# A down projection by seven block products instead of eight, with its residual added by the store

## The chip, the cores and the metric

One Trainium2 chip, all eight cores, one program on each. The metric is device microseconds of the slowest core. A core computes 1024 of the 8192 token rows: cores 2b and 2b+1 share batch b and take alternate groups of 64 rows.

## The reference, cut to what matters

```python
x = x + _layernorm(attention(_layernorm(x), wq, wk, wv, wo))     # x: (4, 2048, 2048) f32, causal, 32 heads on 8 kv heads
def _dequant(wq, scale):
    return (wq.astype(jnp.float32) - 128.0) * scale[:, None]
g = jnp.einsum('bsh,ih->bsi', hidden_state, Wg)                  # hidden_state = _layernorm(x), I = 8192
u = jnp.einsum('bsh,ih->bsi', hidden_state, Wu)
h = jax.nn.silu(g) * u
return jnp.einsum('bsi,hi->bsh', h, Wd)                          # the down projection
x = x + _layernorm(ffn)
```

Weights of the feed-forward part come as int32 and become bf16 by the loading DMA; the zero point of 128 is taken off in SBUF, and the scales are applied to results.

## The kernel before, in words

**First stage (to about 190 us).** SyncE's queue loads 16 tiles of 128 tokens (`xb`, L386). They are normalised, transposed (the first five by TensorE, the others by transposing DMAs, `xt`, L367 to L374), and multiplied with the key and value weights (`k_mm` L612, `v_mm` L625). GpSimd's program loads key weights, value weights (L474, issued from 34.6 to 36.7 us), then copies each transposed tile's own half (`own`, L481 to L484); behind the copy of tile 10 it issues the load of the first query weight (`wq_load(0)`, L490). The first transposing DMA is issued at 65.0 us; each holds SyncE's queue for about 5.5 us, with an input load ahead of it. The query products follow (`q_mms`, L673).

**Attention and output projection**, then the second normalisation. The sum of input and attention (`x2`) goes to a DRAM scratch `x2scr` (L423).

**Gate and up (about 713 to 1464 us).** After four direct blocks there are `NGRP` = 62 groups of seven block products (L838, 56 matmuls each). ScalarE copies chains out of PSUM (L1051) and takes zero points off (L1043), GpSimd adds (`sums`, L554 to L560), VectorE forms weight sums in bf16 (`prep`, L1351 to L1356) and the last chains (`results`, L1364, L1366, L1376). The hidden result `h` is 64 blocks of 128 x 1024 in bf16. 40 stay in SBUF slots; the first 24 go to the scratch `hscr` and are read back when the down stage begins (L434, L440).

**Down (about 1464 to 1912 us).** For each quarter of 512 output columns, eight tiles of 128 tokens have a PSUM bank each, and 16 weight tiles of 128 x 2048 (four blocks of 128 hidden rows) pass through eight buffers (`down_load`, L563; zero point by VectorE, `wzd`, L1300). Behind the reading back of `h` the queue loads the scales (`dsc_b`, L443), and VectorE, which has its wait for them ahead of most zero points, stands 36.9 us. 2048 matmuls of 128x512 (L846) make the stage. VectorE reads each bank once a quarter, times the scale (`y_ev`, L1434), and takes statistics (L1438). In the last quarter the tiles finish one after another; each is normalised (ScalarE L1104, VectorE L1444), added to `x2`, which SyncE's queue reloads from `x2scr` (L450), and stored (L458).

Every engine runs its list in order and waits on semaphores (`e.wait_ge`) where the code says so; the order of work is that of the code.

## Time and profile before

| | us |
|---|---|
| median of 3 runs | 1925.24 |
| lowest and highest run | 1920.1, 1925.92 |
| span of the profiled execution, slowest core (core 1) | 1922.4 |
| span of the fastest core (core 0) | 1901.0 |
| TensorE busy, share of the span | 1829.8, 95% |
| VectorE, ScalarE, GpSimd busy | 1016.2, 933.0, 515.0 |

The profiled execution has no time of its own beside its spans: the 1922.4 us are from the first to the last instruction on core 1. Busy times are sums over instructions, and say nothing on which engine a stage waits for.

### The profile page before, as it was taken

The numbers are of one execution on the slowest core, as the hardware profiler recorded it, in microseconds if no ns is written. First come the engines' busy times: TensorE is split into PE (matmuls) and PEld (weight loads), VectorE is DVE, ScalarE is ACT, GpSimd is POOL, SyncE is SP. The second block draws the span as 40 slices with busy tenths as digits, with TensorE's granted clock in tenths as the row PEclk, the third lists the DMA queues.
The fourth block names the chain that finished last, engine by engine and source line by source line (L and its number), as shares of the span: only waits on it lengthen the run. The fifth ranks groups of instructions, "written<-read, shape, count | busy, mean of one in ns | idle before, by whom it ended". The sixth has DMA issues, their size and how long they took to land.

```text
span 1922.4 us, 28521 instructions; the slowest of 8 cores (1901.0 to 1922.4 us)
## 1 busy us (share of the span) xinstructions
PE 1829.8 (95%) x9444; PEld 897.0 (47%) x9444; DVE 1016.2 (53%) x1726; ACT 933.0 (49%) x1165; POOL 515.0 (27%) x737
## 2 busy tenths in 40 slices
PE   4959899999989999999999999999999999999997
PEld 2425666666534444444444444444444444444443
DVE  5865778887746785555555555555553131031316
ACT  3533588888882236666666666666661000000004
POOL 0001233333340004444444444444442000000000
PEclk9989999999999999999999999999999999999999
DMA  9895323334176645555554444444448644444466
GB/s 203 201 141 77 56 45 67 67 71 73 24 160 186 182 110 102 110 108 109 109 109 87 87 87 87 87 88 88 88 87 193 149 76 77 77 76 77 77 145 259
DMA packets 114623, 206.75 MB, mean 108 GB/s; under 512 B 77585, under 2 KB 77969, under 8 KB 105905
## 3 DMA queue, kind: packets, MB, share of 16 engines
q0 software_dynamic: 30880, 121.71, 36.8%
q1 hardware_dynamic: 83602, 83.22, 16.3%
q8 instruction: 80, 1.31, 0.3%
q14 instruction: 61, 0.50, 0.1%
HBM read 285.13 MB, written 23.07 MB: 160 GB/s over the span
## 4 chain that ended last, share of the span: by engine, by line
PE 85%; DMA 6%; ACT 3%; DVE 3%; issue 2%; SPq 0%; POOL 0%; ACTq 0%; DVEq 0%; POOLq 0%
PE ps L838 39%; PE ps L846 20%; PE ps L756 6%; PE ps L716 6%; PE ps L736 5%; PE ps L673 4%; PE ps L625 2%; ACT slab L996 2%; DMA slab<-dsc 2%; DMA slab<-slab 2%; PE ps L612 2%; DMA slab<-wk_p 1%; DMA slab<-xb 1%; PE ps L783 0%; PE ps L791 0%
## 5 line engine op out<-in xcount | busy, mean ns | idle before, releaser
L838 PE MATMUL ps<-slab 128*128 128x512 bf16 x3472 | 749.9, 379 | 1.6 <-ACT slab L1051 1.6
L838 PEld LDWEIGHTS ps<-slab 128*128 128x128 bf16 x3472 | 339.5, 98 | 411.8 <-issue 2.6
L846 PE MATMUL ps<-slab 128*128 128x512 bf16 x2048 | 444.2, 380 | 3.8 <-DVE slab L1300 3.8
L846 PEld LDWEIGHTS ps<-slab 128*128 128x128 bf16 x2048 | 200.6, 98 | 247.2 <-issue 7.0
L1051 ACT COPY slab<-ps 128x512 f32<-128x512 f32 x310 | 181.3, 585 | 258.0 <-PE ps L838 257.1
L996 ACT ACTIVATE slab<-ps 128x1024 bf16<-128x1024 f32 (+1 forms) x288 | 274.5, 976 | 41.7 <-PE ps L716 37.9
L910 ACT ACTIVATE lnt<-mv,epsv 128x1 f32<-128x1 f32 x40 | 11.9, 298 | 506.4 <-DVE negm L1474 427.5
L1043 ACT ACTIVATE slab<-slab,qt 128x2048 bf16<-128x2048 bf16 x124 | 241.4, 1996 | 12.8 <-DMA slab<-wg_p 7.7
L513 POOL TENSOR_TENSOR slab<-slab,mask_s 128x128 bf16<-128x128 bf16 (+1 forms) x320 | 120.9, 388 | 266.7 <-ACT slab L996 265.3
L1300 DVE TENSOR_SCALAR slab<-slab 128x2048 bf16<-128x2048 bf16 x68 | 45.2, 690 | 272.2 <-DMA slab<-wd_p 235.3
L1364 DVE TENSOR_TENSOR slab<-ps,slab 128x512 f32<-128x512 f32 x62 | 42.9, 692 | 267.1 <-PE ps L838 257.7
L716 PE MATMUL ps<-slab 65*128 65x512 bf16 (+7 forms) x768 | 165.9, 317 | 17.3 <-ACT slab L996 16.8
L736 PE MATMUL ps<-slab 128*128 128x512 bf16 (+7 forms) x768 | 165.0, 316 | 1.4 <-POOL slab L513 1.2
L673 PE MATMUL ps<-slab 128*128 128x256 bf16 x1024 | 148.7, 274 | 4.6 <-DVE qt L1159 4.6
L554 POOL TENSOR_TENSOR slab<-slab 128x512 f32<-128x512 f32 x62 | 105.3, 1699 | 163.3 <-ACT slab L1051 163.2
L563 POOL DMA_DIRECT2D slab<-wd_p x64 | 36.1, 565 | 362.6 <-PE ps L846 357.0
L673 PEld LDWEIGHTS ps<-slab 128*128 128x128 bf16 x1024 | 94.2, 98 | 40.8 <-issue 5.8
L1267 DVE RECIPROCAL slab<-ps 64x512 f32<-64x512 f32 x32 | 107.4, 3355 | 8.2 <-PE ps L736 7.1
L756 PE MATMUL ps<-slab 128*128 128x512 bf16 x512 | 110.7, 379 | 0.0
L557 POOL TENSOR_TENSOR slab<-slab 128x512 f32<-128x512 f32 x62 | 78.3, 1263 | 113.1 <-ACT slab L1051 113.1
L716 PEld LDWEIGHTS ps<-slab 65*128 65x128 bf16 x768 | 69.0, 98 | 60.4 <-issue 36.9
L736 PEld LDWEIGHTS ps<-slab 128*128 128x128 bf16 x768 | 66.4, 97 | 53.8 <-issue 3.3
(113 smaller groups left out, 1593.7 us busy)
## 6 DMA issues: line engine op xcount, KB each, us to landing
slab<-wg_p POOLq DMA_DIRECT2D x64, 512.0 KB, 6.9
slab<-wu_p POOLq DMA_DIRECT2D x64, 512.0 KB, 7.0
slab<-wd_p POOLq DMA_DIRECT2D x64, 512.0 KB, 5.2
slab<-xb SPq DMA_DIRECT2D x16, 1024.0 KB, 7.1
slab<-wq_p POOLq DMA_DIRECT2D x8, 1024.0 KB, 8.1
slab<-xown SPq DMA_DIRECT2D x8, 1024.0 KB, 7.3
x2scr<-slab SPq DMA_DIRECT2D x8, 1024.0 KB, 4.8
slab<-x2scr SPq DMA_DIRECT2D x8, 1024.0 KB, 14.8
```

The source lines that it names most:

```text
L513: ins = e.tensor_tensor(out=view, in0=view, in1=c.mask_s[:, None, :].broadcast_to((128, n, 64)), op=OP.mult)
L554: own.inc(e.tensor_tensor(out=cp[3], in0=cp[3], in1=cp[4], op=OP.add))
L673: ins = e.matmul(bank(c, q_bank(g, p))[:, 0:256], c.xown_t[:, dm * 1024 + p * 128:dm * 1024 + (p + 1) * 128], c.wq[g % 2][:, dm * 256:(dm ...
L716: ins = e.matmul(bank(c, 2 * (i % 2) + b)[:, off:off + n], c.kT[:, g * 2048 + cc * 128:g * 2048 + (cc + 1) * 128], c.qT[g % 2][:, at:at + ...
L736: ins = e.matmul(bank(c, 4 + ch)[:, q0 - ch * 512:q0 - ch * 512 + n], c.v[:, vcol:vcol + 128], c.p[i % PS][:, b * 512 + off:b * 512 + off ...
L756: return e.matmul(bank(c, (p * 4 + j) % 6), c.attT[:, dm * 1024 + p * 128:dm * 1024 + (p + 1) * 128], c.wo[j][:, dm * 512:(dm + 1) * 512], ...
L838: ins = e.matmul(bank(c, chain_bank(n, name)), weight(n, wn)[:, k * 128:(k + 1) * 128], tokens(tn, k), start=(k == 0 and m not in AFTER), ...
L846: return e.matmul(bank(c, DBANK[tt]), hdown(c, ib)[:, tt * 128:(tt + 1) * 128], c.wd[(hq * 16 + i) % DS][:, ic * 512:(ic + 1) * 512], star ...
L996: e.activation(out=c.p[i % PS][:, c0:c1], in_=bank(c, 2 * (i % 2), 2)[:, c0:c1], func=ACT.Exp, bias=0.0, scale=1.0).then_inc(s.exp_done, 1)
L1043: e.activation(out=w, in_=w, func=ACT.Identity, bias=c.zpv, scale=1.0).then_inc(s.w_z, 1)
L1051: e.copy(out=c.cp[n % 2][m], in_=bank(c, chain_bank(n, PRODUCTS[m][0]))).then_inc(s.copied, 1)
L1267: own.inc(e.reciprocal(out=c.rden[nr:nr + 64, 0:512], in_=bank(c, 4)[dr:dr + 64, :]))
```

## The change

The 1024 tokens (two halves of 512), the hidden rows (in units `u` of 2 x 512) and the output columns (in halves `j` of 2 x 512) form 2 x 2 blocks, and each pass (j, u) computes its four block products' sum with seven products instead of eight. Weight sums T1 to T4 and token sums S1 to S4 are formed by VectorE, in bf16, 128 x 2048 each: four T for each of 16 weight passes, four S for each of 8 units. Zero points come off on ScalarE, save for the first and the last weight, where VectorE takes them.

A period `g` covers two tiles of 128 tokens of each half (one in the last four periods, where two units add up in PSUM): seven products of 8 matmuls. TensorE's order in a period is product 1, 5, product 4 of the period before, 6, 3, 2, 7. There are 28 periods of full width and 4 of half. Products chain in PSUM: X holds 1, then +6, +7, +4; Z holds 5, then +3; Y holds 2. After each link the chain is read into an f32 accumulator in SBUF. VectorE has five readings (s1 after product 1, s4 after 4, s2 after 6, z2 after 3, y after 2), each adding PSUM to SBUF in one instruction. ScalarE reads the other two (z1 after 5, s3 after 7) into a staging buffer, and GpSimd adds them to the accumulator (two f32 inputs in SBUF, 128x1024). Down weights are loaded by GpSimd's queue, four at a time, at the start of every second period.

`h` needs other places: all 40 first blocks go to `hscr` (`NSP` 10 for 6), and SyncE's queue reads units 3 to 7 back during the stage. `x2` is written to `out` itself in the attention part; the reload is gone, and each finished tile is added to `out` in DRAM by the storing DMA (`accum_op`, issued by GpSimd). The scales' load is split in two and comes in the last periods; scaling is done per tile on GpSimd (columns 0 to 1023) and VectorE (1024 to 2047), and the last tile is normalised by VectorE. Finally the first query weight is loaded directly behind the value weights. The core of the diff:

```diff
+def chain(c, g, name):
+    b = {"X": 2 * (g % 2), "Y": 4, "Z": 6}[name]
+    return bank(c, b, width(g))
+DOWN = {1: ("X", "A11", "B11"), 2: ("Y", "A12", "B21"), 3: ("Z", "S4", "B22"), 4: ("X", "A22", "T4"),
+        5: ("Z", "S1", "T1"), 6: ("X", "S2", "T2"), 7: ("X", "S3", "T3")}
...
+PASSES = [(0, [0]), (1, [0]), (0, [1]), (1, [1]), (0, [2]), (1, [2]), (0, [3]), (1, [3]),
+          (0, [4]), (1, [4]), (0, [5]), (1, [5]), (0, [6]), (0, [7]), (1, [6, 7])]
+LASTP = NPASS - 1
+WEIGHTS = [(j, u) for j, us in PASSES for u in us]
+PERIODS = [(i, ap) for i in range(LASTP) for ap in range(2)] + [(LASTP, a) for a in range(4)]
+FIRST_LAST = 2 * LASTP
+def width(g):
+    return 1 if g >= FIRST_LAST else 2
+def fresh(g):
+    return PERIODS[g][0] < 2
...
-    e.wait_ge(s.prod, 7 * NGRP)
-    for k in range(NSP):
-        e.wait_ge(s.hs_st[k], 16)
-        e.dma_start(out=c.hback[:, k * 4096:(k + 1) * 4096], in_=c.hscr[k]).then_inc(s.hr_in, 16)
...
+    for u in range(3, 8):
+        e.wait_ge(s.dn4, 4 * (u - 3) + 4)
+        for k in range(2):
+            e.wait_ge(s.hs_st[2 * CHUNK[u] + k], 16)
+            e.dma_start(out=c.raw[u % 3][:, k * 4096:(k + 1) * 4096],
+                        in_=c.hscr[2 * CHUNK[u] + k]).then_inc(s.h_in[u % 2], 16)
+    e.wait_ge(s.dn7, FIRST_LAST)
+    e.dma_start(out=c.dsc_b[0], in_=c.dsc[:, 0:1024].partition_broadcast(128)).then_inc(s.dq_in[0], 16)
...
+    wq_load(0)
     for t in range(NK, NX):
         own(t)
-        if t == 10:
-            wq_load(0)
...
+    def add(g, name):
+        if not staged(g, name):
+            return
+        n = STAGE[(g, name)]
+        e.wait_ge(s.rd_act, ACT_READ[(g, name)])
+        if name == "s3" and not fresh(g):
+            e.wait_ge(s.pool_add, STAGE[(g, "z1")] + 1)
+        into = target(c, g, "C22")
+        e.tensor_tensor(out=into, in0=into, in1=c.stage[n % 2][:, 0:512 * width(g)], op=OP.add).then_inc(s.pool_add, 1)
+    def scale(t):
+        for q in range(2):
+            e.tensor_tensor(out=acc(c, q, t), in0=acc(c, q, t), in1=c.dsc_b[0][:, q * 512:(q + 1) * 512],
+                            op=OP.mult).then_inc(s.y_pool, 1)
+    def accumulate(n):
+        t = TILES[n]
+        e.wait_ge(s.y_fin, n + 1)
+        e.wait_ge(s.x2_st[t % 2], 16 * 4)
+        nq = 4 if t < 4 else 3
+        e.dma_start(out=c.out[t * 128:(t + 1) * 128, 0:nq * 512].rearrange("p (q r) -> p q r", q=nq),
+                    in_=c.acc.rearrange("p (u r) -> p u r", r=512)[:, t:t + 8 * nq - 7:8],
+                    accum_op=OP.add).then_inc(s.out_st, 16)
+        if t >= 4:
+            e.dma_start(out=c.out[t * 128:(t + 1) * 128, 1536:2048], in_=acc(c, 3, t),
+                        accum_op=OP.add).then_inc(s.out_st, 16)
+    for g in range(NG2):
+        i, a = PERIODS[g]
+        if i >= 1 and a == 0 and i + 1 < NW - 1:
+            e.wait_ge(s.dn7, 2 * i)
+            for name in BLOCKS:
+                down_load(i + 1, name)
+        if i == 12 and a == 1:
+            e.wait_ge(s.dn4, 24)
+            for name in BLOCKS:
+                down_load(NW - 1, name)
+        k = g - FIRST_LAST
+        add(g, "z1")
+        if k == 3:
+            scale(SCALED[6])
+        if k == 0:
+            e.wait_ge(s.dq_in[0], 16)
...
+        if 0 <= k < 3:
+            scale(SCALED[2 * k])
+            if k == 2:
+                accumulate(0)
+            scale(SCALED[2 * k + 1])
+        if k == 3:
+            scale(SCALED[7])
+            accumulate(1)
+        add(g, "s3")
+    for n in range(2, NP):
+        accumulate(n)
...
-    def d_mm(hq, tt, i, ic):
-        ib = 4 * ICG[i] + ic
-        return e.matmul(bank(c, DBANK[tt]), hdown(c, ib)[:, tt * 128:(tt + 1) * 128],
-                        c.wd[(hq * 16 + i) % DS][:, ic * 512:(ic + 1) * 512],
...
+                for k in range(4):
+                    t = a * n + h
+                    ins = e.matmul(dst[:, h * 512:(h + 1) * 512],
+                                   token_block(c, u, an)[:, k, t * 128:(t + 1) * 128],
+                                   weight_block(c, m, bn)[:, k * 512:(k + 1) * 512],
...
+    def p4(g):
+        e.wait_ge(s.rd_act, ACT_READ[(g, "s3")])
+        m = PERIODS[g][0] + len(PASSES[PERIODS[g][0]][1])
+        e.wait_ge(s.t_rdy, 4 * m)
+        product(g, 4).then_inc(s.dn4, 1)
...
+        product(g, 1).then_inc(s.dn1, 1)
+        e.wait_ge(s.t_rdy, 4 * m + 1)
+        e.wait_ge(s.s_rdy, 4 * u + 1)
+        if g >= 1:
+            e.wait_ge(s.rd_z2, g)
+        product(g, 5).then_inc(s.dn5, 1)
+        if g >= 1:
+            p4(g - 1)
+        e.wait_ge(s.t_rdy, 4 * m + 2)
+        e.wait_ge(s.s_rdy, 4 * u + 2)
+        e.wait_ge(s.rd_s1, g + 1)
+        product(g, 6).then_inc(s.dn6, 1)
+        if g < NG2 - 1:
+            e.wait_ge(s.s_rdy, 4 * u + 4)
+            e.wait_ge(s.rd_act, ACT_READ[(g, "z1")])
+            product(g, 3).then_inc(s.dn3, 1)
+            if g >= 1:
+                e.wait_ge(s.rd_y, g)
+            product(g, 2).then_inc(s.dn2, 1)
+            e.wait_ge(s.t_rdy, 4 * m + 3)
+            e.wait_ge(s.s_rdy, 4 * u + 3)
+            e.wait_ge(s.rd_s2, g + 1)
+            product(g, 7).then_inc(s.dn7, 1)
...
+    def read(g, name):
+        x, done = {"z1": ("Z", s.dn5), "s3": ("X", s.dn7)}[name]
+        e.wait_ge(done, g + 1)
+        if staged(g, name):
+            n = STAGE[(g, name)]
+            if n >= 2:
+                e.wait_ge(s.pool_add, n - 1)
+            into = c.stage[n % 2][:, 0:512 * width(g)]
+        else:
+            into = target(c, g, "C22")
+        e.copy(out=into, in_=chain(c, g, x)).then_inc(s.rd_act, 1)
...
+        if k == 0:
+            _preload_set(c, e, [ACT.Exp, ACT.Ln])
+        read(g, "z1")
+        if m < NW - 1 and a == 0:
+            zero_d(m, "B11")
+            zero_d(m, "T3")
+        if m < NW - 1 and a == 1:
+            zero_d(m, "B21")
+        if k == 1:
+            final(0)
+        if k == 2:
+            final(1)
+            final(2)
+        if k == 3:
+            final(3)
+        read(g, "s3")
+        if m < NW - 1 and a == 0:
+            zero_d(m, "B22")
...
+        if name == "T1":
+            ins = e.tensor_tensor(out=w("T1"), in0=w("T3"), in1=w("B11"), op=OP.subtract)
+        elif name == "T2":
+            e.wait_ge(s.t_rdy, 4 * m + 1)
+            ins = e.tensor_tensor(out=w("T2"), in0=w("B22"), in1=w("T1"), op=OP.subtract)
+        elif name == "T3":
+            ins = e.tensor_tensor(out=w("T3"), in0=w("B22"), in1=w("T3"), op=OP.subtract)
+        else:
+            e.wait_ge(s.t_rdy, 4 * m + 2)
+            ins = e.tensor_tensor(out=w("T4"), in0=w("B21"), in1=w("T2"), op=OP.subtract)
+        ins.then_inc(s.t_rdy, 1)
...
+        if n == NGRP - 2:
+            e.wait_ge(s.prod, 7 * (NGRP - 2))
+            for name in ("S1", "S2", "S3", "S4"):
+                s_sum(0, name)
+        if n == NGRP - 1:
+            for name in BLOCKS:
+                zero_d(0, name)
+            for name in ("T1", "T2", "T3", "T4"):
+                t_sum(0, name)
...
-    def y_ev(hq, tt):
-        e.wait_ge(s.y_mm, hq * 8 + tt + 1)
-        e.tensor_tensor(out=c.y[tt][:, hq * 512:(hq + 1) * 512], in0=bank(c, DBANK[tt]),
-                        in1=c.dsc_b[:, hq * 512:(hq + 1) * 512], op=OP.mult).then_inc(s.y_ev, 1)
...
+    def read(g, name):
+        x, done, block, sem = {"s1": ("X", s.dn1, "C11", s.rd_s1), "s2": ("X", s.dn6, "C12", s.rd_s2),
+                               "z2": ("Z", s.dn3, "C12", s.rd_z2), "y": ("Y", s.dn2, "C11", s.rd_y),
+                               "s4": ("X", s.dn4, "C21", s.rd_s4)}[name]
+        e.wait_ge(done, g + 1)
...
+        into = target(c, g, block)
+        if fresh(g) and name in ("s1", "s2", "s4"):
+            ins = e.tensor_copy(out=into, in_=chain(c, g, x))
+        else:
+            ins = e.tensor_tensor(out=into, in0=chain(c, g, x), in1=into, op=OP.add)
+        ins.then_inc(sem, 1)
...
+    def early(t):
+        e.wait_ge(s.y_pool, 2 * SCALED.index(t) + 2)
+        for q in range(2):
+            stats(t, q)
+    def late(t, qs=(2, 3)):
+        for q in qs:
+            scaled(t, q)
+        for q in qs:
+            e.wait_ge(s.y_dve, c.n_dve)
+            stats(t, q)
...
+        u = 7 if g == 24 else (g + 2) // 4 if g % 4 == 2 and g < 24 else None
+        read(g, "s1")
+        if u:
+            for name in ("S1", "S2", "S3"):
+                s_sum(u, name)
+        if g == FIRST_LAST - 2:
+            for name in BLOCKS:
+                zero_d(NW - 1, name)
+        if a == 1 and k < 0:
+            for name in ("T1", "T2", "T3"):
+                t_sum(i + 1, name)
+        if k == 0:
+            t_sum(NW - 1, "T3")
+            t_sum(NW - 1, "T4")
+        if g >= 1:
+            read(g - 1, "s4")
+        if k == 1:
+            early(0)
+            finish(0)
+            early(4)
+        if k == 2:
+            early(1)
+            finish(1)
+            late(4)
+            finish(4)
+            early(5)
+        if k == 3:
+            early(2)
+            finish(2)
+            late(5)
+            finish(5)
+        read(g, "s2")
+        read(g, "z2")
+        if k == 3:
+            early(6)
+            late(6)
+            finish(6)
+        read(g, "y")
+        if u:
+            s_sum(u, "S4")
+        if a == 1 and k < 0:
+            t_sum(i + 1, "T4")
+        if k == -1:
+            t_sum(NW - 1, "T1")
+            t_sum(NW - 1, "T2")
+        if 0 <= k < 3:
+            late(k)
+    late(7, (3,))
+    early(7)
+    read(NG2 - 1, "s4")
+    late(7, (2,))
+    finish(7)
+    early(3)
+    late(3)
+    finish(3)
     e.wait_ge(s.y_rstd, NP)
...
-    y_half(NP - 1, 0).then_inc(s.out_add, 1)
+    k = (NP - 1) % 2
+    part = c.acc.rearrange("p (u r) -> p u r", r=512)[:, 3:28:8]
+    e.tensor_scalar(out=part, in0=part, scalar1=c.mv[:, 2 * k:2 * k + 1], scalar2=c.rstd[:, k:k + 1],
+                    op0=OP.subtract, op1=OP.mult).then_inc(s.y_fin, 1)
```

## Rows read from the trace of the kernel before

**Rows 1.** The page's chain that ended last: shares by engine

```profile
PE 85%; DMA 6%; ACT 3%; DVE 3%; issue 2%; SPq 0%; POOL 0%; ACTq 0%; DVEq 0%; POOLq 0%
```

**Rows 2.** Cores: span, mean granted TensorE clock

```profile
core 0: 1901.0 us, clock 0.993
core 1: 1922.4 us, clock 0.989
...
core 4: 1921.2 us, clock 0.988
```

**Rows 3.** Waits of TensorE, 60 to 200 us (total, times, longest): cores 0, 1, 4

```profile
PE ps L612 <- DMA slab<-slab: 6.4, 2, 6.2
...
PE ps L612 <- DMA slab<-slab: 21.0, 1, 21.0
...
PE ps L612 <- DMA slab<-slab: 17.3, 1, 17.3
```

**Rows 4.** Core 1: timeline (start, us) about that wait; the load's time to landing

```profile
116.32 0.53 POOL L479 DMA_DIRECT2D slab<-wq_p  x1
...
145.53 4.90 PE L612 MATMUL ps<-slab 128*128 128x512 bf16 x16 [21.00 <-DMA slab<-slab]
...
slab<-wq_p POOLq DMA_DIRECT2D x1, 1024.0 KB, 32.4
```

**Rows 5.** Window: busy of PE, PEld, DVE, ACT, POOL; clock, DMA share, GB/s

```profile
50.00:60.00 10.00, 9.82 (x61) 4.66 (x59) 8.96 (x23) 3.09 (x6) 0.00 (x0) 1.00 0.96 296
```

**Rows 6.** Groups by line (busy us, mean ns); one line's durations min/median/max; landing

```profile
L846 PE MATMUL ps<-slab 128*128 128x512 bf16 x2048 | 444.2, 380 | 3.8 <-DVE slab L1300 3.8
...
L1364 DVE TENSOR_TENSOR slab<-ps,slab 128x512 f32<-128x512 f32 x62 | 42.9, 692 | 267.1 <-PE ps L838 257.7 <-POOL slab L557 6.1 <-POOL slab L560 3.3
...
L1438 DVE BATCH_NORM_STATS2 qt<-slab 128x6 f32<-128x512 bf16 x32 | 20.1, 683 | 1.1
...
L1043 ACT ACTIVATE slab<-slab,qt 128x2048 bf16<-128x2048 bf16 x124 | 241.4, 1996 | 12.8 <-DMA slab<-wg_p 7.7 <-DMA slab<-wu_p 5.1
...
L1051 ACT COPY slab<-ps 128x512 f32<-128x512 f32 x310 | 181.3, 585 | 258.0 <-PE ps L838 257.1 <-issue 0.8
...
L557 POOL TENSOR_TENSOR slab<-slab 128x512 f32<-128x512 f32 x62 | 78.3, 1263 | 113.1 <-ACT slab L1051 113.1
...
L1351 DVE TENSOR_TENSOR slab<-slab 128x1024 bf16<-128x1024 bf16 x62 | 42.7, 688 | 18.7 <-ACT slab L1043 18.7
...
L1406 DVE TENSOR_TENSOR slab<-slab 128x4096 bf16<-128x4096 bf16 x1 | 2.3, 2281 | 0.0
...
L1315 DVE TENSOR_SCALAR slab<-slab,mv,rstd 128x2048 f32<-128x2048 f32 x8 | 10.8, 1347 | 6.3 <-ACT rstd L913 6.3
...
L1355 DVE TENSOR_TENSOR slab<-slab x62: 692/1570/1809, 706.5 to 1445.5; 128x1024 bf16<-128x1024 bf16 x62
...
slab<-wd_p POOLq DMA_DIRECT2D x64, 512.0 KB, 5.2
```

**Rows 7.** Timeline about 1445 us: GpSimd's addition and VectorE's sum

```profile
1444.45 2.10 POOL L554 TENSOR_TENSOR slab<-slab 128x512 f32<-128x512 f32 x1 [2.10 <-ACT slab L1051]
...
1445.52 1.57 DVE L1355 TENSOR_TENSOR slab<-slab 128x1024 bf16<-128x1024 bf16 x1
```

**Rows 8.** Timeline about 1464 us: the down stage begins

```profile
1464.18 2.10 PE L846 MATMUL ps<-slab 128*128 128x512 bf16 x9
1464.45 0.69 DVE L1366 TENSOR_TENSOR slab<-ps,slab 128x512 f32<-128x512 f32 x1 [1.03 <-PE ps L838]
```

**Rows 9.** Timeline: last stretch of matmuls; window about its start (columns as rows 5)

```profile
1861.11 51.06 PE L846 MATMUL ps<-slab 128*128 128x512 bf16 x228 [2.22 <-DVE slab L1300]
...
1860.00:1865.00 5.00, 3.89 (x11) 1.53 (x12) 2.50 (x5) 0.21 (x1) 0.00 (x0) 0.67 0.61 144
```

**Rows 10.** Timeline: last addition; stores, 512 KB each, median us to landing

```profile
1916.82 1.28 DVE L1444 SCALAR_TENSOR_TENSOR slab<-slab,rstd 128x1024 f32<-128x1024 bf16 x1 [0.27 <-ACT slab L1104]
...
out<-slab SPq DMA_DIRECT2D x16, 512.0 KB, 3.0
```

More of the change, by code:

```diff
@@ new lines, in product @@
+    def product(g, name):
+        i, a = PERIODS[g]
+        which, an, bn = DOWN[name]
+        us = PASSES[i][1]
+        dst = chain(c, g, which)
+        n = width(g)
+        for h in range(n):
+            for x, u in enumerate(us):
+                m = i + x
+                for k in range(4):
[3 more added lines that the diff above has]
+                                   weight_block(c, m, bn)[:, k * 512:(k + 1) * 512],
+                                   start=(x == 0 and k == 0 and name in (1, 2, 5)),
+                                   stop=(x == len(us) - 1 and k == 3), skip_group_check=True)
+        return ins
@@ L1111, in dve_program @@
+    for n in range(4, NP):
+        final(n)
 def dve_program(c, e):
```

347 lines of the change are left out of this document (199 added, 148 removed).

## The prediction

> **What bounds the kernel now.** The chain that ended last comes first. TensorE holds 85% of it [rows 1]. A matmul less is therefore time less, if nothing slower takes its place. Next come the spans of the cores, because the metric is the slowest one. They spread over 21 us (1901.0 on core 0, 1922.4 on core 1) although all do the same work [rows 2]. The waits of TensorE between 60 and 200 us explain the spread: one wait for a transposing DMA takes 6.4 us on core 0, 17.3 on core 4 and 21.0 on core 1 [rows 3]. The timeline shows what lies beside it. The query weight's load is issued at 116.32, lands 32.4 us later, and TensorE resumes at 145.53 [rows 4]. In the down stage the groups of instructions give TensorE 444.2 us for 2048 matmuls, 0.2169 us each [rows 6]. Its only waits there are short.
>
> **Terms of the sum, against the span of 1922.4 us.**
>
> **1. Matmuls.** Eight block products become seven in each of 16 weight passes: 16 x 7 x 16 = 1792 matmuls for 2048. The 256 that go are worth 256 x 0.2169 = **-55.5 us**. No product changes its shape, so the rate stays.
>
> **2. Query weight.** The load moves from behind GpSimd's sixth copy to directly behind the values' weights. GpSimd issues it at about 37 us and no transposing DMA is under way until about 65. Taking each core's own wait out of its span gives 1894.6 (core 0), 1901.4 (core 1) and 1903.9 (core 4): the slowest becomes core 4, and the gain is 18.5. The restart adds to it, since 16 matmuls took 4.90 us there. I take **-20 us**. Bounds: 0, if the transposes are slow for another reason, and -23, all that core 1 lost. The cost at the new place: the DMA engines are 0.96 busy from 50 to 60 us [rows 5], so inputs 5 to 7 may land some us later. Work on values covers that; 3 us if it does not.
>
> **3. Entry of the stage.** Before, the down product started at 1464.18, ahead of VectorE's last addition for the gate and up stage (1464.45, 0.69 us) [rows 8]. Now it waits for that addition: 1464.45 + 0.69 + 0.15 - 1464.18 = 1.1 us at least. VectorE has also eight more bf16 sums, 1.2 us each, and four short additions in the last two groups, ahead of it in order: at most 5. I take **+3 us**.
>
> **4. Steady periods.** A period is 7 products of 8 matmuls, 12.15 us, a product 1.735. Prices: a VectorE bf16 sum costs 0.688 us for 1024 elements and 2.281 for 4096, so 0.52 ns an element and 0.16 fixed, and one of 2048 costs 1.22. Its PSUM reading was 0.692 for 512; 1024 lie between 0.69 and 1.38, and with the same fixed part it is 1.23. ScalarE reads 512 in 0.585, so 1024 in about 1.0, and takes the zero point off 2048 in 1.996. GpSimd adds 512 in 1.263; the added 1024 lie between 1.26 and 2.53, and I take 2.3 [rows 6].
>
> VectorE's load is 5 x 1.2 = 6 us in a plain period and 11 in one with four weight sums (14 of them, the odd periods) or four token sums (7 of them). The order decides more than the load. Product 7 adds to the bank from which reading s2 must be finished, and is due at 6 x 1.735 = 10.4. VectorE's list to there in a period with weight sums: s1 from 2.0 to 3.2, three sums to 7.0, s4 to 8.2, s2 to 9.4. The margin is 0.9 us.
>
> Into it comes GpSimd. A GpSimd addition began at 1444.45 and took 2.10 us instead of 1.26, as VectorE was in bf16 sums; VectorE's next sum, started at 1445.52, ended at 1447.09, 0.54 after GpSimd's end [rows 7]. That form has a median of 1.570 us where its twin takes 0.688 [rows 6]. Each of the two engines stood behind the other's whole instruction. The Trainium skill (SBUF — State Buffer, Who interferes with whom) says the same: a VectorE instruction with two SBUF inputs and a GpSimd one that reads SBUF share a read interface, and the first blocks the other for its whole length. Read as 0.9 us a meeting, as the twin's row has it, 14 periods with two meetings would lose 14 x (1.8 - 0.9) = 13 us; by the rule a meeting costs up to GpSimd's whole instruction, and two lose 14 x (4.6 - 0.9) = 52.
>
> Here GpSimd's additions are 2.3 long. The addition of s3 runs from 1.4 to 3.7 and holds the first sum 0.5 us. That of z1 is ready at 4.9, when the first sum ends, and the second has to wait for the first's result: GpSimd slips in and costs 2.3. Together 2.8, less the margin: 1.9 us of waiting for product 7. ScalarE shifts this. Four loads are issued at 3.7 us of an even period. The first lands 5.2 later [rows 6]; the others follow at 3.0, which is what a load holds the DMA engines. The second zero point is off at 13.9, s3 is read at 15.0 and its addition runs from 3.0 to 5.3 of the odd period: then both additions are in the way and 3.5 are lost. If VectorE is first by a tenth, only one is (1.4). I take 1.8 for each of 14 odd periods: **+25 us**. Bounds: 0, if the additions fall into gaps, and 14 x 3.7 = 52. Periods with token sums lose nothing by the same count: there GpSimd issues its four loads between its two additions.
>
> A long wait costs more than itself. After a wait of 2.22 us at 1861.11 the granted clock was 0.67 of full between 1860 and 1865, the lower level (1.2 GHz) for part of it, and 11 matmuls took 3.89 us instead of 2.39 [rows 9]. That is 1.5 us more for a wait of this length, up to 14 x 1.5 = 21; I keep it for the range, as most waits should stay below.
>
> **5. The end.** In the last four periods readings have half the width (0.61 behind one another, 0.69 alone). VectorE's list: 21 readings of about 0.6 to 1.2, together 13 us; two weight sums, 2.4; for each of eight tiles four statistics (0.683 [rows 6]), two scalings (0.69) and the finish (0.7), 4.6 a tile or 37. That is 52 us beside 48.6 of TensorE. VectorE enters it some 6 late, since the period before holds six weight sums instead of four, and TensorE waits there about 2 for the first sum of the last weight. GpSimd's own scalings have two inputs in SBUF too and cost VectorE's about 4, and it idles about 5 for products whose readings are due. The last tile adds a logarithm, an exponential and one pass of 2048 elements (1.347 [rows 6]), 2.3 together. That is 6 + 52 + 4 + 5 + 2.3 = 69, about 21 us after TensorE would have ended unhindered. Then a GpSimd-issued store of 1 MB that adds in DRAM. The nearest rows are 3.0 us for a plain half of it and 5.2 for a GpSimd-issued load [rows 10]; it reads and writes, and another tile's store is just ahead. Bounds 5 and 12; I take 8 with the issue. From the unhindered end of TensorE to the end of the span: 29 us. Before, TensorE ended at 1912.17 and the last addition at 1918.10 [rows 9, 10], and the span at 1922.4: 10.2. So **+19 us**, between +9 and +32. The reloading of 8 MB of residual goes, but it was hidden under matmuls and gives nothing; likewise the 36.9 us in which VectorE waited for the scales' load.
>
> Sum: -55.5 - 20 + 3 + 25 + 19 = -28.5, a span of 1893.9. The span of before lies 2.8 below the median of the runs (1922.4 against 1925.2; the runs go from 1920.1 to 1925.9), so I expect a median of 1897.
>
> **The rivals.**
> *VectorE keeps pace.* GpSimd's additions fall beside readings, which they did not hold up (0.692 whatever ran), and the odd periods take 12.15. For it: load is 11 of 12.15. Against it: the 0.9 margin. The time is 1897 - 25 = 1872.
> *The lock decides (slower than before).* In every odd period both additions get ahead of VectorE's sums, and each wait drops the clock: 14 x 3.7 = 52 and 21 for the clock instead of 25 give 1897 + 27 + 21 = 1945. It passes the time of before once stage waits cost 25 + 28 = 53 us, 3.8 for an odd period, clock included. For it: the median of 1.570. Against it: the order of arrival has to be bad each time. The skill's rule above speaks for this one.
> *The load's move gives nothing.* The transposes are slow beside input loads too, and the wait stays: 1897 + 20 = 1917. Against it: earlier transposes took 5.5 us beside such loads.
> *The end is dearer.* Storing with addition runs at a fraction of a plain store's rate, and eight of them queue: another 13 to 20 us, 1910 to 1917.
>
> **Chances.** The forecast (1882 to 1910) 0.45; VectorE keeps pace 0.22; the lock decides 0.13; the load's move gives nothing 0.10; the end is dearer 0.10. A change of 0.3% (6 us, so 1919.5 to 1931) is about what a measurement of this kernel can tell from none. Faster: 0.45 + 0.22 and most of the last two, 0.79. Same: 0.08, from the upper parts of these and the lower part of the lock. Slower: 0.13. The range from 1866 (VectorE keeps pace and the end costs the least) to 1930 leaves out the lock case and little else.
>
> **What would show it.** The down product's line with 1792 matmuls and about 389 us. No wait over 7 us of TensorE for a transposing DMA on any core, and spans within some 8 us of each other. In the down stage, waits of TensorE for the VectorE reading of PSUM, of 1 to 4 us, about once in 24 us. GpSimd's additions of 1024 elements at more than their shortest duration, and VectorE's 2048-element sums between 1.2 and 3.5 us. VectorE busy nearly without a gap in the last 50 us, and some 28 us between the last matmul's unhindered place and the end. The prediction is wrong if waits fall on ScalarE's readings instead (loads landing later than I have them), if the sums are dearer than 1.22, or if the slowest core still carries the wait for a transpose.

## The result, and the profile after

The changed kernel takes 1981.0 us against 1925.6 for the kernel before on the same chip: 1.0284 times as long, 95% interval 1.0259 to 1.0308. The forecast was 1897. Its profiled execution spans 1974.2 us on core 1, where the kernel before has 1922.4. (Times and ratios leave out executions that ran at a lowered clock on one die or both, one of four here; of old_wq below only two remain, and it has no ratio.)

First the page's chain, to be held against [rows 1], and the cores, against [rows 2].

```profile
PE 77%; DVE 6%; DMA 6%; issue 4%; ACT 4%; POOL 1%; DVEq 0%; ACTq 0%; POOLq 0%; SPq 0%
```

```profile
core 0: 1957.4 us, clock 0.976
core 1: 1974.2 us, clock 0.971
...
core 4: 1973.6 us, clock 0.974
```

TensorE's share fell from 85% to 77%, and other engines came onto the chain. Next the groups of the down stage (busy us, mean ns, then the idle time and its releasers), against [rows 6]:

```profile
L1005 PE MATMUL ps<-slab 128*128 128x512 bf16 x1792 | 418.0, 396 | 70.2 <-DVE slab L1730 45.5 <-ACT slab L1290 17.8 <-DVE slab L1667 3.5
...
L1730 DVE TENSOR_TENSOR slab<-ps,slab 128x1024 f32<-128x1024 f32 x128 | 152.7, 1219 | 50.1 <-PE ps L1005 47.7
...
L682 POOL TENSOR_TENSOR slab<-slab 128x1024 f32<-128x1024 f32 x52 | 129.4, 2488 | 261.4 <-ACT slab L1290 261.4
...
L1277 ACT ACTIVATE slab<-slab,qt 128x2048 bf16<-128x2048 bf16 x56 | 112.0, 2003 | 98.4 <-DMA slab<-wd_p 98.4
```

L1730 is VectorE's reading of PSUM, L1290 ScalarE's, L682 GpSimd's addition and L1277 the zero point. The 1792 matmuls would take 388.7 us at the rate of before, and took 418.0; and 70.2 us of waiting stand where 3.8 stood. Two windows over the same 390 us, of before and of after, show the same (columns as [rows 5]: 0.216 us a matmul at a clock of 1.00, and 0.231 at 0.95):

```profile
1470.00:1860.00 390.00, 387.32 (x1794) 175.24 (x1792) 69.03 (x105) 0.00 (x0) 31.16 (x56) 1.00 0.51 95
```

```profile
1470.00:1860.00 390.00, 338.05 (x1464) 145.49 (x1462) 304.85 (x214) 153.28 (x104) 154.16 (x106) 0.95 0.47 103
```

The balance of the two profiled spans on core 1, with what the prediction had:

| part | measured, us | predicted |
|---|---|---|
| 256 matmuls fewer | -55.5 | -55.5 |
| head (stage starts at 1450.24 for 1464.18, less the entry) | -16.9 | -20 |
| wait at the stage's entry | +3.0 | +3 |
| other waits of TensorE, steady periods (53.4, less 3.8 of before) | +49.6 | +25 |
| matmuls slower than 0.2169 us (418.0 - 388.7) | +29.3 | 0, up to 21 in the range |
| waits of TensorE in the last four periods (3.5 + 5.9 + 4.4) | +13.8 | in the +19 |
| from the last matmul to VectorE's last instruction (11.2 for 5.9) | +5.3 | in the +19 |
| from there to the end of the span (27.5 for 4.3) | +23.2 | in the +19 |
| sum | +51.8 | -28.5 |

Of the 29.3 us of slower matmuls, 21.2 fall in the steady periods, 1.7 behind the wait at the entry and 6.4 in the last four periods (each stretch of matmuls in the timeline against 0.2169 us a matmul).

**Where the waits come from.** The timeline of core 1 shows one period with weight sums, and ahead of it one with token sums (start, us, instruction, [idle before]). L1688, L1691 and L1693 are S1 to S3, L1667, L1670 and L1672 are T1 to T3:

```profile
1598.43 2.17 POOL L649 DMA_DIRECT2D slab<-wd_p  x4
1599.67 4.39 DVE L1691 TENSOR_TENSOR slab<-slab 128x2048 bf16<-128x2048 bf16 x1
1600.57 2.39 POOL L682 TENSOR_TENSOR slab<-slab 128x1024 f32<-128x1024 f32 x1
...
1603.98 1.21 DVE L1693 TENSOR_TENSOR slab<-slab 128x2048 bf16<-128x2048 bf16 x1
1605.12 4.80 DVE L1730 TENSOR_TENSOR slab<-ps,slab 128x1024 f32<-128x1024 f32 x4
...
1607.61 13.93 PE L1005 MATMUL ps<-slab 128*128 128x512 bf16 x56 [2.54 <-DVE slab L1730]
...
1615.94 3.06 POOL L682 TENSOR_TENSOR slab<-slab 128x1024 f32<-128x1024 f32 x1 [1.56 <-ACT slab L1290]
1616.70 3.37 DVE L1672 TENSOR_TENSOR slab<-slab 128x2048 bf16<-128x2048 bf16 x1
1620.00 4.80 DVE L1730 TENSOR_TENSOR slab<-ps,slab 128x1024 f32<-128x1024 f32 x4
...
1622.49 5.77 PE L1005 MATMUL ps<-slab 128*128 128x512 bf16 x26 [0.95 <-DVE slab L1730]
```

A sum of 1.22 us takes 3.37 or 4.39 when a GpSimd addition lies beside it, and ends about 1.1 us after the addition does (1602.96 and 1604.06; 1619.00 and 1620.07). Four readings then stand behind it and run back to back, and TensorE waits for the second of them. The durations of T3 and of S2 (min/median/max) show how often: T3 is held in nine of 15 periods, S2 in five of seven.

```profile
L1672 DVE TENSOR_TENSOR slab<-slab x15: 1211/3375/3382, 1468.4 to 1871.6; 128x2048 bf16<-128x2048 bf16 x15
...
L1691 DVE TENSOR_TENSOR slab<-slab x7: 1225/4389/4392, 1479.7 to 1810.4; 128x2048 bf16<-128x2048 bf16 x7
```

The readings of 1024 columns themselves never vary (median 1.216, maximum 1.226): with one of their inputs in PSUM they are not held up.

Which instruction goes first is not settled by the starts that the trace records. S2 above started 0.9 us ahead of the addition and was held for 3.17 us, longer than the addition took. In another period the addition started 0.9 us into S2 as well, and S2 was through in 1.23 us; the third sum was held instead:

```profile
1659.98 1.23 DVE L1691 TENSOR_TENSOR slab<-slab 128x2048 bf16<-128x2048 bf16 x1
1660.88 2.52 POOL L682 TENSOR_TENSOR slab<-slab 128x1024 f32<-128x1024 f32 x1
1661.12 3.37 DVE L1693 TENSOR_TENSOR slab<-slab 128x2048 bf16<-128x2048 bf16 x1
```

**What a wait does to the clock.** The windows behind the wait of 2.54 us:

```profile
1607.60:1611.60 4.00, 3.99 (x11) 1.47 (x12) 3.45 (x3) 1.48 (x2) 0.00 (x0) 0.57 0.72 145
1611.60:1615.60 4.00, 4.00 (x20) 1.81 (x19) 2.48 (x3) 2.93 (x3) 2.36 (x1) 1.00 0.00 0
```

11 matmuls in the first 4 us, at 1.2 GHz for most of it, and 20 in the next, at 2.4: the stretch of 56 took 13.93 instead of 12.15 us. Behind the wait of 0.95 us, 26 matmuls took 5.77, hardly more than 5.64. But the length of the wait alone does not decide it. Another wait of 2.54 us cost nothing:

```profile
1818.38 12.25 PE L1005 MATMUL ps<-slab 128*128 128x512 bf16 x56 [2.54 <-DVE slab L1730]
...
1818.30:1822.30 4.00, 3.92 (x19) 1.83 (x20) 3.69 (x4) 2.78 (x2) 0.00 (x0) 1.00 1.06 212
```

Of the eight waits of 2.4 to 2.8 us that core 1 has in the steady periods, six were followed by 1.6 to 1.8 us of loss and two by none. Core 0 has stretches of both kinds too, behind waits of 2.52 and 2.53 us. What tells them apart is not shown.

**The end.** First VectorE's last instruction and the last store's issue. Then the landings of the stores issued in the last 35 us, by size, with the DMA share (0.96) and GB/s (163) of these 35 us, and the same for 5 us in their middle:

```profile
1945.34 1.35 DVE L1839 TENSOR_SCALAR slab<-slab,mv,rstd 128x2048 f32<-128x2048 f32 x1 [0.79 <-ACT rstd L1096]
...
1947.29 1.19 POOL L696 DMA_DIRECT2D out<-slab  x1 [0.49 <-issue]
```

```profile
out<-slab POOLq DMA_DIRECT2D x2, 768.0 KB, 19.3
out<-slab POOLq DMA_DIRECT2D x1, 1024.0 KB, 23.0
...
1940.00:1975.00 35.00, 0.00 (x0) 0.00 (x0) 5.58 (x10) 3.66 (x7) 5.54 (x5) 0.50 0.96 163
1955.00:1960.00 5.00, 0.00 (x0) 0.00 (x0) 0.00 (x0) 0.00 (x0) 0.00 (x0) 0.50 1.13 206
```

From 1950 to 1967 us the trace gives 202 to 209 GB/s, so 5.1 us for each MB, and the last tile's store lands 23.0 us after its issue, against 3.0 in [rows 10], because the stores of the tiles before it are still under way.

**The head.** The wait for the transposing DMA of [rows 3] is gone on every core (0.9 us at most). In its place, where the kernel before had one of 2.9 us on core 1, stands one for VectorE (6.2 to 7.4 over the cores), and the query weight lands in 10.3 us instead of 32.4:

```profile
PE ps L774 <- DVE slab L1393: 6.4, 1, 6.4
```

### The profile page after: what moved, and what is told of

It is laid out like the page before. It is cut to its first block, busy times and chain, and to the rows that moved or that the text cites. A ratio compares the mean times of both kernels' runs of the same rounds, so it can differ in the third digit from the quotient of the medians.

```text
span 1974.2 us, 29401 instructions; the slowest of 8 cores (1955.9 to 1974.2 us)
## 1 busy us (share of the span) xinstructions
PE 1801.5 (91%) x9188; PEld 875.4 (44%) x9188; DVE 1310.2 (66%) x1895; ACT 1100.0 (56%) x1279; POOL 687.6 (35%) x825
## 4 chain that ended last, share of the span: by engine, by line
PE 77%; DVE 6%; DMA 6%; issue 4%; ACT 4%; POOL 1%; DVEq 0%; ACTq 0%; POOLq 0%; SPq 0%
PE ps L987 38%; PE ps L1005 14%; PE ps L905 5%; PE ps L865 5%; PE ps L885 5%; PE ps L822 4%; DMA slab<-wd_p 3%; PE ps L774 3%; DVE slab L1730 2%; ACT slab L1179 2%; PE ps L761 2%; DMA slab<-xb 1%; DMA slab<-wk_p 1%; DMA slab<-wv_p 1%; POOL slab L682 1%
## 5 line engine op out<-in xcount | busy, mean ns | idle before, releaser
L987 PE MATMUL ps<-slab 128*128 128x512 bf16 x3472 | 750.0, 379 | 5.0 <-ACT slab L1234 4.2
L987 PEld LDWEIGHTS ps<-slab 128*128 128x128 bf16 x3472 | 339.4, 98 | 415.5 <-issue 6.8
L1005 PE MATMUL ps<-slab 128*128 128x512 bf16 x1792 | 418.0, 396 | 70.2 <-DVE slab L1730 45.5
L1005 PEld LDWEIGHTS ps<-slab 128*128 128x128 bf16 x1792 | 179.4, 101 | 308.9 <-issue 120.3
L1179 ACT ACTIVATE slab<-ps 128x1024 bf16<-128x1024 f32 (+1 forms) x288 | 274.6, 976 | 42.5 <-PE ps L865 38.6
L1226 ACT ACTIVATE slab<-slab,qt 128x2048 bf16<-128x2048 bf16 x124 | 241.5, 1997 | 17.1 <-DMA slab<-wg_p 17.0
L682 POOL TENSOR_TENSOR slab<-slab 128x1024 f32<-128x1024 f32 (+1 forms) x60 | 139.6, 2327 | 291.3 <-ACT slab L1290 291.3
L1730 DVE TENSOR_TENSOR slab<-ps,slab 128x1024 f32<-128x1024 f32 (+1 forms) x148 | 166.3, 1147 | 64.1 <-PE ps L1005 61.2
L1594 DVE TENSOR_TENSOR slab<-ps,slab 128x512 f32<-128x512 f32 x62 | 42.9, 692 | 246.1 <-PE ps L987 236.3
L1290 ACT COPY slab<-ps 128x1024 f32<-128x1024 f32 (+1 forms) x64 | 61.1, 955 | 191.0 <-PE ps L1005 191.0
L1277 ACT ACTIVATE slab<-slab,qt 128x2048 bf16<-128x2048 bf16 x56 | 112.0, 2003 | 98.4 <-DMA slab<-wd_p 98.4
L822 PEld LDWEIGHTS ps<-slab 128*128 128x128 bf16 x1024 | 93.8, 97 | 40.5 <-issue 5.9
L905 PE MATMUL ps<-slab 128*128 128x512 bf16 x512 | 110.7, 379 | 0.0
## 6 DMA issues: line engine op xcount, KB each, us to landing
slab<-hscr SPq DMA_DIRECT2D x10, 1024.0 KB, 13.8
```

What stands on the lines that cost most here:

```text
L682: e.tensor_tensor(out=into, in0=into, in1=c.stage[n % 2][:, 0:512 * width(g)], op=OP.add).then_inc(s.pool_add, 1)
L822: ins = e.matmul(bank(c, q_bank(g, p))[:, 0:256], c.xown_t[:, dm * 1024 + p * 128:dm * 1024 + (p + 1) * 128], c.wq[g % 2][:, dm * 256:(dm ...
L905: return e.matmul(bank(c, (p * 4 + j) % 6), c.attT[:, dm * 1024 + p * 128:dm * 1024 + (p + 1) * 128], c.wo[j][:, dm * 512:(dm + 1) * 512], ...
L987: ins = e.matmul(bank(c, chain_bank(n, name)), weight(n, wn)[:, k * 128:(k + 1) * 128], tokens(tn, k), start=(k == 0 and m not in AFTER), ...
L1005: ins = e.matmul(dst[:, h * 512:(h + 1) * 512], token_block(c, u, an)[:, k, t * 128:(t + 1) * 128], weight_block(c, m, bn)[:, k * 512:(k + ...
L1179: e.activation(out=c.p[i % PS][:, c0:c1], in_=bank(c, 2 * (i % 2), 2)[:, c0:c1], func=ACT.Exp, bias=0.0, scale=1.0).then_inc(s.exp_done, 1)
```

## The experiments

Each was compared with the kernel before on its own chip (medians 1925.3 to 1928.0 us). The line numbers of an experiment are shifted by its edit.

### Additions against sums

**narrow_adds.** GpSimd's additions over 64 columns instead of 1024 (512 in the last four periods).

```diff
-        into = target(c, g, "C22")
-        e.tensor_tensor(out=into, in0=into, in1=c.stage[n % 2][:, 0:512 * width(g)], op=OP.add).then_inc(s.pool_add, 1)
+        into = target(c, g, "C22")[:, 0:64]
+        e.tensor_tensor(out=into, in0=into, in1=c.stage[n % 2][:, 0:64], op=OP.add).then_inc(s.pool_add, 1)
```

> The changed kernel with GpSimd's additions cut to 64 of their 1024 (or 512) columns, so that the rest of these two chains is left out; all waits and all other work stay. Theory (a VectorE sum with two inputs in SBUF stands behind a GpSimd addition for its whole length): the second and third weight sum and the second token sum fall to 1.22 us, TensorE's waits for VectorE's readings fall from 45 us to under 10, the half clock with them, 1920 to 1935 us. Rival (VectorE has too much work in its order whoever runs beside it): waits of 35 us or more stay, 1965 to 1981. Second rival (ScalarE, held up by loads): its 18 us of waits stay or grow in place of the others, 1940 to 1960.

Measured 1912.3 us, ratio 0.9930 (0.9905 to 0.9955): 69 us less than the changed kernel, and below the 1920 to 1935 of the theory. The stage's matmuls, then T3, S1 and S2:

```profile
L1005 PE MATMUL ps<-slab 128*128 128x512 bf16 x1792 | 396.4, 384 | 23.9 <-DVE slab L1730 12.2 <-ACT slab L1290 8.1 <-DVE slab L1596 3.0
...
L1672 DVE TENSOR_TENSOR slab<-slab 128x2048 bf16<-128x2048 bf16 x16 | 22.0, 1378 | 0.0
...
L1688 DVE TENSOR_TENSOR slab<-slab x7: 1212/1215/1217, 1479.0 to 1757.5; 128x2048 bf16<-128x2048 bf16 x7
L1691 DVE TENSOR_TENSOR slab<-slab x7: 1224/1225/1226, 1480.7 to 1758.8; 128x2048 bf16<-128x2048 bf16 x7
```

Waits fell by 46.3 us and slow matmuls by 21.6, together 67.9, where the two profiled spans differ by 64.0. In all seven periods the four loads are issued beside S1, which takes 1.22 us. In the changed kernel's first token-sum period S2 runs beside the issuing with no addition behind it, and takes 1.23. So it is the addition that holds a sum, not the issuing. The edit isn't pure, though: with short additions GpSimd also gets to the loads earlier, and ScalarE stands 76.4 us for weight blocks instead of 98.4. The 69 us hold some of that too.

**narrow_sums.** The reverse: from the third weight and the third unit on, VectorE's sums cover 128 of 2048 columns; GpSimd's additions are whole.

```diff
-        w = lambda x: weight_block(c, m, x)
+        cut = 2048 if m < 2 or m == NW - 1 else 128
+        w = lambda x: weight_block(c, m, x)[:, 0:cut]
...
-        h = lambda x: token_block(c, u, x)
+        cut = 512 if u < 2 else 32
+        h = lambda x: token_block(c, u, x)[:, :, 0:cut]
```

> The changed kernel with VectorE's weight and token sums cut to a sixteenth of their columns (128 of 2048) from the third weight and the third token unit on, so that the rest of these sums is left out; GpSimd's additions stay whole. It takes away the lock and 5 us of work in 19 of 21 heavy periods. Theory (lock alone): no better than with narrow additions, 1908 to 1920 us. Rival (the work of the sums counts beside the lock): clearly below that, 1885 to 1900.

Measured 1929.9 us, ratio 1.0023 (1.0008 to 1.0037): by the ratios 50 less than the changed kernel. Neither expectation held; both lay below 1920.

```profile
L1005 PE MATMUL ps<-slab 128*128 128x512 bf16 x1792 | 400.8, 387 | 36.5 <-ACT slab L1290 21.5 <-DVE slab L1732 12.0 <-DVE slab L1596 3.0
```

The waits for VectorE's readings are nearly gone outside the last four periods (10.4 of the 12.0 us lie in these), as they must be with almost no sums. 21.5 us of waits for ScalarE stay, so there is a second cause, and it isn't VectorE's load: ScalarE's readings stand behind zero points whose weight blocks haven't landed. ScalarE stands 102.7 us for such blocks.

### Loads and additions in another order

**loads_first.** The four loads of an even period are issued ahead of the addition of s3 of the period before, not behind it. All work is done.

```diff
-        if i >= 1 and a == 0 and i + 1 < NW - 1:
-            e.wait_ge(s.dn7, 2 * i)
-            for name in BLOCKS:
-                down_load(i + 1, name)
...
+        if g + 1 < NG2 and PERIODS[g + 1][1] == 0 and 1 <= PERIODS[g + 1][0] < NW - 2:
+            e.wait_ge(s.dn7, g + 1)
+            for name in BLOCKS:
+                down_load(PERIODS[g + 1][0] + 1, name)
         add(g, "s3")
```

> The changed kernel with the four weight loads of every second period issued ahead of GpSimd's addition of s3 instead of behind it, about 2.4 us earlier. If ScalarE's waits for landings hold TensorE (18 us of its waits, and part of those for VectorE, whose weight sums need the zero points off), these 18 us fall to under 8 and the time to 1962 to 1972. If the lock alone counts, the additions only move and the time stays within 5 us, 1976 to 1986.

Measured 1955.1 us, ratio 1.0152 (1.0128 to 1.0176): 26 less, and below the 1962 to 1972 expected. ScalarE's waits for loads fell from 98.4 to 42.5 us and TensorE's for ScalarE to 2.2; those for VectorE stayed. The profile is of core 0, where the changed kernel has 42.9 for VectorE and 13.5 for ScalarE:

```profile
PE ps L1004 <- DVE slab L1729: 48.6, 21, 5.9
...
PE ps L1004 <- ACT slab L1289: 2.2, 1, 2.2
```

Two additions now follow one another, and S1 stands behind both:

```profile
1591.58 4.70 POOL L682 TENSOR_TENSOR slab<-slab 128x1024 f32<-128x1024 f32 x2
1591.86 5.51 DVE L1687 TENSOR_TENSOR slab<-slab 128x2048 bf16<-128x2048 bf16 x1
```

**wait_only.** The loads stay where the change put them, but in periods with sums GpSimd's additions wait until VectorE has formed the third.

```diff
         n = STAGE[(g, name)]
+        p = g if name == "z1" else g + 1
+        if p < FIRST_LAST:
+            i, a = PERIODS[p]
+            u = 7 if p == 24 else (p + 2) // 4 if p % 4 == 2 and p < 24 else None
+            if u:
+                e.wait_ge(s.s_rdy, 4 * u + 3)
+            if a == 1:
+                e.wait_ge(s.t_rdy, 4 * (i + 1) + 3)
         e.wait_ge(s.rd_act, ACT_READ[(g, name)])
```

> The changed kernel in full, the four loads issued where the change issues them (behind the addition of s3), but in a period in which VectorE forms sums GpSimd's additions wait for the third sum. This is the half of polite_adds that loads_first lacks. My theory: the lock on the SBUF reads is the larger part and the late loads a smaller one, and the two add: waits of TensorE for VectorE fall from 56 to about 20 us, those for ScalarE stay at 15 to 25 us (the loads still come behind an addition, and a later one), so 1925 to 1935. Rival: the additions pushed back push the loads back too, and ScalarE's zero points, and with them the third sum on which the additions wait; then waits for ScalarE exceed 35 us and the time is 1945 or more. Second rival: the order of the loads does not matter once the additions wait, and the time is that of polite_adds, 1916.

Measured 1988.7 us, ratio 1.0318 (1.0300 to 1.0337): by the ratios some 7 us more than the changed kernel, with intervals that overlap, so nothing gained and perhaps a little lost. My theory of two causes that add was wrong, and the first rival right: the waits for VectorE fell as expected, those for ScalarE rose far above 35. TensorE's waits, and what stands in GpSimd's queue:

```profile
PE ps L1013 <- ACT slab L1298: 59.5, 16, 7.7
PE ps L1013 <- DVE slab L1738: 17.2, 8, 5.9
```

```profile
1609.15 2.36 POOL L690 TENSOR_TENSOR slab<-slab 128x1024 f32<-128x1024 f32 x1 [6.27 <-DVE slab L1701]
1611.45 2.17 POOL L649 DMA_DIRECT2D slab<-wd_p  x4
...
1616.78 2.00 ACT L1285 ACTIVATE slab<-slab,qt 128x2048 bf16<-128x2048 bf16 x1 [9.94 <-DMA slab<-wd_p]
...
1623.31 21.88 PE L1013 MATMUL ps<-slab 128*128 128x512 bf16 x92 [5.54 <-ACT slab L1298]
```

The lock is avoided (waits for VectorE 17.2 for 45.5), but the loads are issued 8.9 us behind T4's sum, after the addition held back, where the changed kernel has them 3.4 behind it; ScalarE stands 145.9 us for weight blocks instead of 98.4, and TensorE waits for ScalarE.

**polite_adds.** Both edits together; all work is done.

> The run with the loads first, and GpSimd's additions of s3 and z1 made to wait until VectorE has done its third weight or token sum of that period, so that they run beside readings, which have one input in SBUF. All the work is there. Theory (the lock between additions and sums is the cost, not the work): sums at 1.22 us, TensorE's waits for VectorE's readings fall from 49 us to under 15; 1905 to 1922 us, that is 34 to 50 less than with the loads first alone. Rival (GpSimd's two additions, now late, hold up ScalarE's staging buffers, and TensorE waits for ScalarE instead): 1940 to 1956.

Measured 1915.6 us, ratio 0.9941 (0.9925 to 0.9957): 66 less than the changed kernel, 40 less than loads_first, 73 less than wait_only.

```profile
L1012 PE MATMUL ps<-slab 128*128 128x512 bf16 x1792 | 395.7, 383 | 25.0 <-DVE slab L1737 18.1 <-ACT slab L1297 3.2 <-DVE slab L1603 3.0
...
L1682 DVE TENSOR_TENSOR slab<-slab 128x2048 bf16<-128x2048 bf16 x16 | 22.3, 1392 | 0.0
```

The gain of 66 isn't the sum of the two parts (26 and about -7). Loads first takes away TensorE's waits for ScalarE and leaves those for VectorE; the additions held back take away those for VectorE and make those for ScalarE three times as long. Only with both edits are both low. Reordering gives, with all the work present, nearly what leaving out the additions gives (69).

**polite_read_first.** polite_adds, and ScalarE reads s3 ahead of T3's zero point.

```diff
-            zero_d(m, "T3")
...
         read(g, "s3")
         if m < NW - 1 and a == 0:
+            zero_d(m, "T3")
             zero_d(m, "B22")
```

> The run with the polite additions, and ScalarE reading s3 ahead of taking the zero point off block T3, not behind it. If anything of TensorE's waits is left with ScalarE's order, 2 to 8 us less than the polite additions alone; if those waits are gone with the earlier loads, within 2 us of it.

Measured 1914.4 us, ratio 0.9934 (0.9916 to 0.9952), not to be told from polite_adds; waits for ScalarE 3.9 us for 3.2. What was left was not ScalarE's.

### The adding store

**plain_store.** The changed kernel without `accum_op` on its stores; the residual is not added.

```diff
-                    in_=c.acc.rearrange("p (u r) -> p u r", r=512)[:, t:t + 8 * nq - 7:8],
-                    accum_op=OP.add).then_inc(s.out_st, 16)
+                    in_=c.acc.rearrange("p (u r) -> p u r", r=512)[:, t:t + 8 * nq - 7:8]).then_inc(s.out_st, 16)
...
-            e.dma_start(out=c.out[t * 128:(t + 1) * 128, 1536:2048], in_=acc(c, 3, t),
-                        accum_op=OP.add).then_inc(s.out_st, 16)
+            e.dma_start(out=c.out[t * 128:(t + 1) * 128, 1536:2048], in_=acc(c, 3, t)).then_inc(s.out_st, 16)
```

> The changed kernel with its 12 stores plain: the addition of the residual in DRAM is left out. Theory (the adding stores run at about 5 us for 1 MB and queue behind one another at the end): the 26 us from the last store's issue to the end of the span fall to about 5, and 1957 to 1963 us. Rival (the end is set by the order in which the tiles finish, and any store takes the same): within 4 us of the changed kernel, 1977 to 1985.

Measured 1958.4 us, ratio 1.0169 (1.0148 to 1.0190): 23 less. The waits of the stage did not move (42.0 us for VectorE and 19.6 for ScalarE). The stores of the last 60 us now land so (the like of the 19 to 23 us above):

```profile
out<-slab POOLq DMA_DIRECT2D x4, 1024.0 KB, 5.2
out<-slab POOLq DMA_DIRECT2D x4, 768.0 KB, 6.0
...
1940.00:1945.00 5.00, 0.00 (x0) 0.00 (x0) 4.58 (x10) 3.16 (x5) 1.31 (x2) 0.54 1.01 370
```

The trace shows 325 to 388 GB/s while they run, against 202 to 209.

**narrow_plain.** narrow_adds with the plain store: neither the whole additions nor the residual.

> Narrow additions and plain stores together (most of two chains and the residual left out). If the two costs add up, 69 and 23 us less than the changed kernel, 1885 to 1893 us; if the stores only filled time that the lock had made, 1900 to 1910.

Measured 1890.9 us, ratio 0.9814 (0.9796 to 0.9831): 90 less than the changed kernel, for 69 + 23 = 92. These two parts do add: they are on the path one behind the other.

**polite_plain.** polite_adds with the plain store; only the residual is left out.

> The kernel of polite_adds (all additions done, loads first, additions behind the third sum) with a plain store in place of the adding one; it leaves out the adding of the residual. If the adding store costs 23 us whatever the stage ahead of it does, as in the changed kernel, 1893 (1890 to 1897), equal to narrow additions with a plain store (1891). If in polite_adds VectorE and not the queue of stores sets the end, the gain is under 10 us: 1906 or more. That is also the price of the seven products with the residual to be added in some free way.

Measured 1893.8 us, ratio 0.9828 (0.9811 to 0.9846), 22 less than polite_adds by the ratios. The store's price holds in a kernel that doesn't wait in the stage: 1.1% of the time.

### The query weight

**head_only.** The kernel before with only the load moved.

```diff
+    wq_load(0)
     for t in range(NK, NX):
         own(t)
-        if t == 10:
-            wq_load(0)
```

> The kernel before with the first query weight's load moved directly behind the value weights' loads, nothing else. Theory (the load slowed the transposes beside it): the long wait for a transposing DMA (6.4 to 21.0 us by core) goes, a wait of up to 7 us appears earlier where inputs land later; 1906 to 1912 us. Rival (the transposes are slow anyway): the wait stays and the time is 1920 to 1926.

Measured 1913.1 us, ratio 0.9931 (0.9911 to 0.9952): 12 to 13 less than before, just above the 1906 to 1912 expected. The wait for the transposing DMA is gone (0.5 us at most on any core), and core 2, now the slowest, has this in the same stretch:

```profile
PE ps L624 <- DVE slab L1158: 8.0, 1, 8.0
```

**old_wq.** The changed kernel with the load at its old place.

> The changed kernel with the first query weight loaded at its old place, behind the copy of tile 10. The move alone gave the kernel before 12.6 us. If the parts add, 1981 + 12.6 = 1994 (1990 to 1998), with TensorE waiting 17 to 21 us for the transposing DMA on the slowest core. If the slowest core of the changed kernel is set by its down stage and not by its head, the move is worth less here: within 5 us of 1981.

1987.9 and 1993.2 us in the two executions that can be compared. Against 1.0284 x 1928.0 = 1982.8 for the changed kernel on this chip that is 5 to 10 us more, less than the 12.6 expected to add. One of the two lies in the first expectation's range, neither in the second's; two executions don't settle the size. The slowest core, 7, waits 13.8 us for the transposing DMA, less than the 17 to 21 expected.

## Why the prediction was wrong, step by step

**The mechanism was named; where it strikes and what follows it were not.** The prediction failed in term 4, the steady periods, and after that in term 5, the end. The profiled span is 80 us above the forecast one. The steady periods make 46 of them (49.6 of waits and 21.2 of slower matmuls, for 25). The last four periods and the end make 30 (13.8 + 6.4 + 5.3 + 23.2 = 48.7, for 19). The head makes 3, and the slower matmuls at the entry 2.

- **Term 4, 1.8 us for each odd period.** The rule it cited (the Trainium skill, SBUF — State Buffer, Who interferes with whom) held for T3, and for S1 in loads_first: one addition costs the sum nearly the addition's whole duration, 2.15 us (3.37 for 1.22), and two in a row 4.3 (5.51). It did not hold in the order of starts: S2 was held although it had started first. The size for the odd periods came out near: twelve waits for VectorE's readings make 19.7 us there, and one behind the last weight's zero points 1.7, for the 25. That is partly luck, as none is like the 1.8 taken for each: eight are of 0.9 to 1.4 us and four of 2.4 to 3.5.
- **Token-sum periods lose nothing.** False, and the step that failed. S1 and S2 are held in them, S2 to 4.39 us in five of seven. Six waits for VectorE's readings make 13.8 us, five of them of 2.5 to 2.8 us each. The four loads issued between the two additions were to leave VectorE room. They take 2.17 us, and the addition behind them comes ahead of the sum that started 0.9 us before it.
- **ScalarE's readings at nothing.** "Wrong if waits fall on ScalarE's readings instead": 17.8 us did. The prediction had a load land in 5.2 us [rows 6], the others at 3.0. In the stage the median is 9.6 us, and ScalarE stands 98.4 us for them. The loads' place in GpSimd's queue, behind an addition, is what loads_first mends. wait_only shows that the same place can cost 59.5 us once additions are held back.
- **The clock kept out of the sum.** "Most waits should stay below" the length that costs it. Ten waits of the steady periods were followed by a loss of 1.4 to 2.9 us each, and the 21.2 us there use up all of the 21 that the range allowed. Length alone is not the test: two waits of 2.44 and 2.54 us cost nothing.
- **Term 5, the end.** The price of the store was mis-sized: 8 us taken, 5 to 12 as bounds, 27.5 measured from VectorE's last instruction, issue included. Its rival "the end is dearer" had the mechanism (a fraction of the plain rate, stores that queue), and its 13 to 20 us more cover it. VectorE's part was to end about 21 us behind an unhindered TensorE. It ended 31 behind: 13.8 of waits, 6.4 of slower matmuls and 11.2 of tail.
- **Term 2, -20 us.** -12 to -13 by head_only, -16.9 in the profile of core 1. The stall went, as predicted on every core. What was put at up to 3 us for inputs that land later is the term that was mis-sized: a wait of 6 to 8 us for VectorE's work on keys stands there.
- **Terms 1 and 3** held: 1792 matmuls, -55.5 us in count, and 3.0 us of waiting at the entry. The cores' spans, forecast within 8 us of each other, spread over 18.
- **The bound on the lock's rival.** "It passes the time of before once stage waits cost 53 us." They cost 71 with the clock (49.6 + 21.2). The rival's 52 and 21 are near these two, but by luck: it laid all 52 us to VectorE's readings in odd periods, where 19.7 fell, and had nothing for token-sum periods and ScalarE. It got a chance of 0.13. Its 1945 and the dearer end together, 1945 + 20 = 1965, would have been 16 short. The two were priced as alternatives though nothing in them excludes one another.
- **Where the gain of the seven products went.** polite_adds (0.9941) and head_only (0.9931) are equal within their intervals: even with the stage mended, the 55.5 us are paid out again. 21.2 go to waits (25.0 for 3.8), 7.0 to slower matmuls (395.7 for 388.7) and 32.2 to the end (42.4 from the last matmul, 1871.1, to 1913.5, for 10.2). That is 60 us, on different cores, for the 55.5. Of the end's share the adding store makes 22 (polite_plain), and 10.4 of the waits lie in the last four periods.

What stays open: why an addition goes ahead of a sum that started before it in five periods and not in a sixth, why waits of equal length lower the clock once and not the next time, and what holds VectorE's work in the head by 6 to 8 us.
